# Reordering the last group of a two-layer gated cross-attention kernel with mixture-of-experts

**Profiler page.** The page is one execution under the profiler, slowest core; times in us unless marked ns, Lnnn a source line. Parts: engine busy times, 40 slices in busy tenths (PEclk is TensorE's granted clock), DMA queues, the critical chain, the costliest instruction groups (busy, mean ns, idle before and its releaser), DMA issues.

```text
span 399.2 us, 9150 instructions
## 1 busy us (share of the span) xinstructions
PE 381.8 (96%) x3568; PEld 307.6 (77%) x3568; DVE 277.9 (70%) x890; ACT 224.6 (56%) x400; POOL 78.3 (20%) x145
## 2 busy tenths in 40 slices
PE   8999999999999999999999999999999899979797
PEld 8778886566789877877889878878879687767585
DVE  4648756256997786756887867655687768798553
ACT  3776635666666577346666576356664383357330
POOL 3544003040400230600400230602000411401100
PEclk9999999999999999999999999999999999999999
DMA  8853421001121108010223026000113044000000
GB/s 209 200 130 85 107 58 51 0 2 48 35 55 56 54 17 199 27 51 26 57 55 108 2 60 156 26 0 5 55 56 108 0 106 109 29 0 2 2 13 13
DMA packets 23345, 23.67 MB, mean 59 GB/s; under 512 B 5960, under 2 KB 17880, under 8 KB 23176
## 3 DMA queue, kind: packets, MB, share of 16 engines
q1 hardware_dynamic: 23304, 23.10, 22.5%
HBM read 21.82 MB, written 1.28 MB: 58 GB/s over the span
## 4 chain that ended last, share of the span: by engine, by line
PE 74%; DVE 15%; ACT 4%; POOL 2%; issue 2%; DMA 1%; SPq 0%; DVEq 0%; POOLq 0%; ACTq 0%
PE ps L1402 9%; PE ps L1409 8%; PE ps L1757 8%; PE ps L1406 7%; PE ps L1403 7%; PE ps L1544 7%; PE ps L1516 6%; PE ps L1533 4%; PE ps L1668 3%; PE ps L1648 3%; PE ps L1593 2%; DVE b_nrm L986 2%; DVE b_stat L975 2%; PE ps L1555 2%; PE ps L1414 2%
## 5 line engine op out<-in xcount | busy, mean ns | idle before, releaser
L745 POOL TENSOR_TENSOR b_rs<-b_mv,eps 128x4 f32<-128x4 f32 (+1 forms) x13 | 6.4, 491 | 199.8 <-DVE b_mv L980 199.8
L1757 PE MATMUL ps<-down_w,hid 128*128 128x128 f32 x320 | 43.1, 282 | 1.2 <-DVE hid L1187 0.6
L1757 PEld LDWEIGHTS ps<-down_w,hid 128*128 128x128 f32 x320 | 38.4, 191 | 7.1 <-issue 2.6
L1380 ACT ACTIVATE hid<-ps 128x512 f32<-128x512 f32 (+1 forms) x50 | 25.5, 512 | 22.0 <-PE ps L1406 20.4
L943 DVE TENSOR_SCALAR probs<-probs 120x512 f32<-120x512 f32 x64 | 26.6, 432 | 14.8 <-ACT probs L1287 12.7
L1287 ACT ACTIVATE probs<-ps 120x512 f32<-120x512 f32 x64 | 33.0, 603 | 5.6 <-PE ps L1516 5.6
L1293 ACT COPY qT<-ps 128x512 f32<-128x512 f32 x32 | 18.6, 585 | 28.9 <-PE ps L1544 28.9
L1516 PE MATMUL ps<-qT,kT 64*120 64x128 f32 x512 | 32.2, 275 | 0.2
L1516 PEld LDWEIGHTS ps<-qT,kT 64*120 64x120 f32 x512 | 29.2, 180 | 3.8 <-issue 3.8
L1544 PE MATMUL ps<-probs,v 120*64 120x128 f32 x512 | 30.9, 274 | 0.0
L1555 PE MATMUL ps<-wo_s,qT 128*128 128x128 f32 x256 | 30.6, 276 | 0.3 <-DVE qT L954 0.3
(11 more groups left out here) (251 smaller groups left out, 917.1 us busy)
## 6 DMA issues: line engine op xcount, KB each, us to landing
rb<-rden_rows SPq DMA_DIRECT2D x32, 256.0 KB, 3.9
qT<-disp_rows SPq DMA_DIRECT2D x18, 256.0 KB, 4.9
c_in<-in_ctx_dram SPq DMA_DIRECT2D x8, 240.0 KB, 3.6
probs<-disp_rows SPq DMA_DIRECT2D x6, 256.0 KB, 6.6
x_in<-in_x_dram SPq DMA_DIRECT2D x4, 256.0 KB, 3.0
xs<-in_L_xattn_Wkv_dram SPq DMA_DIRECT2D x1, 1024.0 KB, 6.9
hid<-in_L_ffn_w_dram SPq DMA_DIRECT2D x2, 512.0 KB, 6.3
out_dram<-xs SPq DMA_DIRECT2D x3, 256.0 KB, 2.3
```

Of the source, the lines that this page charges most:

```text
L1757: last = pe.matmul(bank(of("down4", h), t)[:, b * D:(b + 1) * D], hid[:, i, b * N:(b + 1) * N], down_w[:, i, :], start=(i == EB and b == f ...
```

**Starting point.**

| | us |
|---|---|
| median of 3 runs (400.33 to 401.86) | 401.47 |
| the profiled execution's own time | 400.88 |
| its span in the trace | 399.2 |
| PE busy, whole span | 381.8 (96%) |
| DVE busy, whole span | 277.9 (70%) |
| ACT busy, whole span | 224.6 (56%) |
| 355 to 360 us: PE, DVE, ACT busy of 5 | 3.00, 4.21, 2.45 |
| 370 to 375 us: PE, DVE, ACT busy of 5 | 3.30, 2.60, 1.92 |
| 380 to 395 us: PE busy of 15 | 15.00 |

**Task.**

```python
def _L1_xattn_ref(decoder_input, encoder_output, ...):
    ...
    for h in range(NUM_HEADS):
        s = STRIDE_LIST[h]
        K_h, V_h = K[:, h, ::s, :], V[:, h, ::s, :]
        scores = jnp.einsum('btd,bsd->bts', Q[:, h], K_h) * scale
        attn = jax.nn.softmax(scores, axis=-1)
        head_outs.append(jnp.einsum('bts,bsd->btd', attn, V_h))
    return jnp.stack(head_outs, axis=2).reshape(B, T, D_MODEL) @ Wo.T + bo
def _L1_ffn_ref(x, ...):
    shared = (silu(x @ sfc1.T) * (x @ sfc2.T)) @ sfc3.T
    top_w, top_idx = jax.lax.top_k(x @ gate_w.T, 2)
    top_w = jax.nn.softmax(top_w, axis=-1)
    ...                                   # dispatch: the two weights of each token
    h = jax.nn.silu(jnp.einsum('td,ehd->teh', xf, w1))
    moe = jnp.einsum('teh,te,edh->td', h, dispatch, w2)
    return moe + shared
x = x + jnp.tanh(g_xattn[1]) * _L1_xattn_ref(_layernorm(x), ctx_1024, ...)
x = x + jnp.tanh(g_ffn[1]) * _L1_ffn_ref(_layernorm(x), ...)
```

**Modification.** The order of the steps in the last group.

Only `tail_steps` changes. The sums of elements 0 and 1 stand ahead of the maximum of element 2, the turns of element 1 ahead of the scores of element 3, the residual and the statistics of half A ahead of the subtraction of element 3, and the gate of half A ahead of the turns of element 3. Half A's expert products are spread around half B's mix, merge and output projection, and the second product of half B stands ahead of its first down product.

```diff
-            yield from [("b_scores", 2), ("b_probs", 0), ("b_exp", 1), ("b_max", 2), ("b_shift", 2), ("b_scores", 3), ("b_mix", 0)]
-            yield from [("b_probs", 1), ("b_exp", 2), ("b_sums", 0), ("b_sums", 1), ("b_max", 3), ("b_mix", 1), ("b_merge", 0), ("b_merge_turn", 0)]
-            yield from [("b_probs", 2), ("b_shift", 3), ("b_out1", 0), ("b_exp", 3), ("b_mix", 2), ("b_ln4_stats", 0)]
-            yield from [("b_probs", 3), ("b_sums", 2), ("b_ln4", 0), ("b_turn4", 0), ("b_xt_lo", 0), ("b_gate", 0), ("b_sums", 3), ("b_mix", 3)]
-            yield from [("b_up4", 0, 0), ("b_merge", 1), ("b_gate_turn", 0), ("b_up4", 1, 0), ("b_merge_turn", 1), ("b_up4", 2, 0), ("b_up4", 3, 0)]
-            yield from [("b_gate_share", 0), ("b_out1", 1), ("b_up4", 4, 0), ("b_ln4_stats", 1), ("b_up4", 5, 0), ("b_up4", EB, 0), ("b_gate_pick", 0)]
-            yield from [("b_ln4", 1), ("b_up4", EB + 1, 0), ("b_up4", EB + 2, 0), ("b_up4", EB + 3, 0), ("b_up4", EB - 2, 0), ("b_up4", EB - 1, 0)]
+            yield from [("b_scores", 2), ("b_sums", 0), ("b_probs", 0), ("b_exp", 1), ("b_mix", 0), ("b_sums", 1), ("b_max", 2)]
+            yield from [("b_probs", 1), ("b_scores", 3), ("b_shift", 2), ("b_mix", 1), ("b_exp", 2), ("b_merge", 0), ("b_max", 3), ("b_merge_turn", 0), ("b_out1", 0)]
+            yield from [("b_ln4_stats", 0), ("b_shift", 3), ("b_probs", 2), ("b_exp", 3), ("b_mix", 2), ("b_ln4", 0), ("b_turn4", 0), ("b_sums", 2)]
+            yield from [("b_gate", 0), ("b_xt_lo", 0), ("b_probs", 3), ("b_sums", 3), ("b_up4", 0, 0), ("b_mix", 3), ("b_up4", 1, 0), ("b_up4", 2, 0)]
+            yield from [("b_merge", 1), ("b_gate_turn", 0), ("b_up4", 3, 0), ("b_up4", 4, 0), ("b_merge_turn", 1), ("b_up4", 5, 0), ("b_gate_share", 0)]
+            yield from [("b_up4", EB, 0), ("b_out1", 1), ("b_ln4_stats", 1), ("b_up4", EB + 1, 0), ("b_gate_pick", 0)]
+            yield from [("b_ln4", 1), ("b_up4", EB + 2, 0), ("b_up4", EB + 3, 0), ("b_up4", EB - 2, 0), ("b_up4", EB - 1, 0)]
             yield from [("b_turn4", 1), ("b_dT", 0), ("b_xt_lo", 1), ("b_gate", 1), ("b_down4", EB, 0), ("b_down4", EB + 1, 0), ("b_gate_turn", 1)]
             ups = iter([name[1] for name in TAIL_UP4])
-            yield from [("b_up4", next(ups), 1), ("b_bc", 0, 0), ("b_bc", 1, 0)]
+            yield from [("b_up4", next(ups), 1), ("b_bc", 0, 0), ("b_bc", 1, 0), ("b_up4", next(ups), 1)]
```

**Estimate beforehand.** Until about 376.7 us VectorE's fixed order and short hops between engines bound the last group, then TensorE almost to the end. Terms +1.5 + 0.35 - 1.2 - 0.35 = +0.3 us gave 401.8 us, range 400.0 to 403.4.

**Effect.** Change in run time: +0.7%.

The changed kernel took 403.93 us (median; 402.30 to 405.91) against 401.47 us (400.33 to 401.86): ratio 1.007, 95% interval 1.0045 to 1.0094, so slower by about 2.5 us, clear of the noise.

The account below looks back on a forecast made before the run.

Parts of the forecast that it names:

- the delay of half B's scaling: In the last group, half B's scaling, at 365.93 us before, was put near 367.4, 1.5 us late.
- the sum: Time at which TensorE enters its gapless stretch: +1.5 + 0.35 - 1.2 - 0.35 = +0.3 us.
- Element 3's subtraction near 359.8 us, with half A 0.5 us earlier: On VectorE, the subtraction, at 357.43 us before, moves behind half A's residual and statistics; half A gains only about 0.5 us.
- The copies of element 3 near 364.2 us: On ScalarE, the copies, at 361.82 us before, stand behind the 1.28 us table load and half A's copies (0.40, 0.26).
- Half of the copies' delay is slack: Between element 3's copies and half B's scaling, half the delay was slack, leaving the scaling 1.5 us late.
- up to 376.7 us: In the last group, from 344.7 us until about 376.7, no engine was taken to be full.
- 1.2 us come back at half B's turn: Half B's turn no longer waits behind two products held by a VectorE multiplication, now ahead of the normalization: 1.2 us back.
- 0.35 us are lost at the normalization: Ahead of half B's normalization, the moved multiplication and the gate's picks outlast GpSimd's step: about 0.35 us lost.
- 0.35 us are saved by the early second product: Half B's second product fills 0.35 us of the 0.64 us TensorE waited before the first down product.
- Strongest way to slower: Half B's whole 2.4 us delay reaches the normalization and the returned 1.2 us does not come: about 403.9 us.

**Why the prediction was wrong.**

Main cause: the new order of the middle, in which element 3 stands behind half A on every engine. It costs about 1.3 us at full clock (402.3 us against 401.0 us over the executions that held it). It also leaves TensorE thinner from 350 to 365 us (10.88 us of work where the kernel before had 11.98), and in 9 of 15 executions the mean clock fell to between 0.975 and 0.996, which cost 1.4 us and more on top. The difference of the medians, 2.5 us, holds both. With the middle put back on all engines and everything else of the change kept, the kernel took 400.29 us (ratio 0.9985 to the kernel before, 0.9975 to 0.9996), and no execution's mean clock fell below 0.999. Two steps of the prediction failed: the delay of half B's scaling, put at 1.5 us and measured at 2.38, and the clock, for which the sum had no term.

- **Element 3's subtraction near 359.8 us, with half A 0.5 us earlier.** Wrong. Half A's residual came at 359.30 us against 359.38 before; the subtraction behind it and its statistics started at 360.57. The scores of element 3, ahead of element 0's mix before, now stand right ahead of element 1's on TensorE, and that mix came at 354.83 us instead of 354.41. With element 3's maximum moved behind half A's scaling, VectorE waited 1.25 us ahead of that scaling, where it had done the maximum before.
- **The copies of element 3 near 364.2 us, behind the table load and half A's two copies.** The mechanism was there, the copies came at 364.77 us. The load took 1.28 us, and the next activation followed it within 0.02 us. The Trainium skill (ScalarE: Activation LUTs, What ACT_TABLE_LOAD costs) states about 1283 ns for the load, with which the trace agrees, and about 1.38 us of drain beside it, of which this trace shows nothing.
- **Half of the copies' delay is slack, so half B's scaling is 1.5 us late.** This is the step that sets the first miss: the scaling was 2.38 us late (368.31 against 365.93). The predicted 1.5 of 2.4 us was itself more than half. The copies were 2.95 us late and not 2.4; slack took up 0.77 us of it, as the copies had been done 0.94 us ahead of element 3's mix before (362.87 and 363.81) and the mix now came at 365.99, 2.18 us late; and a second product of half A ahead of half B's merge put 0.26 us back (367.82 against 365.38). TensorE was not free there, as the prediction had it up to 376.7 us: in the kernel before it was busy all 5 us from 365 to 370. The prediction also followed one chain, through the subtraction, the exponential and the load, as the chain of waits does. There were two: TensorE had the turns of element 3 behind half A's gate, at 364.08 us, whatever ScalarE did, and the first product of half A ahead of their mix. With VectorE's order alone put back the executions at full clock took 402.4 us, with TensorE's and ScalarE's order alone put back 402.4 to 403.9 us; only both together gave the time back.
- **1.2 us come back at half B's turn, 0.35 us are lost at the normalization, 0.35 us are saved by the early second product.** Right in kind and size: 1.16 us (2.78 us late at the normalization, 1.62 us at the turn), 0.40 us (2.78 less 2.38), and 0.38 us (1.68 us late at the first down product, 1.30 us at the end). With the first term at its true size the sum is 2.38 + 0.40 - 1.16 - 0.38 = 1.24 us, which the trace's 1.3 us bear out.
- **The clock.** The prediction had no term for it; the trace of the kernel before showed it full throughout the group. This is the second miss: about 1.2 of the 2.5 us, where the first is 0.9 (1.24 us against 0.3). With 18 dummy products in TensorE's waits, which left the other engines' chain as it was, the median was 402.12 us and none of twelve executions took more than 403.00. A trace that caught the fall, of the kernel with VectorE's order alone put back, shows 1.00, 1.00, 1.00, 0.73, 0.50, 0.50, 0.56 from 356 to 363 us, behind three microseconds in which TensorE was busy 0.4 to 0.6 us each. 0.50 and 1.00 are 1.2 and 2.4 GHz; the two levels are those that the Trainium skill names (TensorE: Matmul & The Clock Gate, Part 1).
- **Strongest way to slower, about 403.9 us: the whole 2.4 us reach the normalization and the 1.2 us do not come back.** The number is that of the result, by chance, as the mechanism is not: the delay did reach the normalization, but the 1.2 us came back, and the clock made up the difference.

What stays open: in the kernel before, 16 of 46 executions also had a mean clock of 0.991 to 0.996, at a cost of about 0.9 us only (medians of 401.8 and 400.9 us). No trace caught one of these, and none caught a fall in the changed kernel itself, so where the clock fell in them is not known. That thin work in the middle brings it down is shown by the dummies only as a whole. That the rest of the change gains 0.6 us is measured as a whole; which of its parts gains it was not tried.

**What to carry to other kernels.**

When a piece is moved back in a list that several engines walk, follow it on each engine: a chain of waits names the release that came last, and another engine's fixed order can hold the same piece until almost the same moment, so that undoing one of them returns nothing. An order whose TensorE waits look free can still have a price where the engine is already thin: compare the granted clock of all executions, not of the traced one alone, before a difference of half a per cent is explained. Dummy products that end before the wait does are a cheap way to tell the clock's part from the order's.

**What the runs showed of the hardware that was not expected.**

The same program takes either road from one execution to the next: of 15 executions of the changed kernel six kept the full clock (401.94 to 402.41 us) and nine did not (403.69 to 411.08 us). The thin work alone did not decide it: from 356 to 359 us TensorE was busy 0.44, 0.41 and 0.42 us of each microsecond in an execution that kept 1.00, and 0.60, 0.44 and 0.41 us ahead of the fall that was traced in the kernel with VectorE's order put back. One fall of some 3.4 us at half clock was enough for 2 us: that kernel took 402.4 us at full clock and 404.6 us in the execution whose trace shows it.
